# A routed feed-forward kernel over 16 samples: start-up loads, vector order, first routes, broadcast transfers and tail reordered

## What was changed

It has five parts. The loads of sample 3 are issued ahead of the store of sample 0's route, where they stood behind its broadcasts. In block 1 the weighting of block 0 goes ahead of the normalising of sample 2 and of the routing steps of sample 1, which are spread over blocks 1 to 3 in another way. The route of sample 1 is turned in block 4 and kept there. Each broadcast of a route is one transfer with the four heads as an outer dimension, where it was four transfers, and sample 0's first broadcast is split into four groups where it was three. In the tail the projection of sample 14 and the bias of sample 15 come two blocks earlier, and the last projection's matmuls have another order.

```diff
+FIRST_STEPS = {1: (5, 9), 2: (9, 13), 3: (13, 19), 4: (19, 19)}
 STEPS = {5: (0, 3), 6: (3, 4), 7: (4, 5), 0: (5, 8), 1: (8, 10), 2: (10, 13), 3: (13, 15), 4: (15, 19)}
...
+    if p == SAMPLES - 1 and g in (5, 7):
+        return ("project1", p - 1) if g == 5 else (None, None)
...
+def turned_in(k):
+    if k in (0, 4):
+        return k // 4
+    s = k // BLOCKS + 1
+    return s if k % BLOCKS == 5 and s > 1 and real(s) else None
...
-                for a in range(HPT):
-                    first = (c * HPT + a) * EXPERTS
-                    src = route_d[s, first:first + EXPERTS].rearrange("(b e) t -> b (e t)", b=1).to_broadcast([HD, GROUPS * COLS])
-                    sp.dma_start(wb[c][HD * a:HD * (a + 1)].rearrange("p g t -> p (g t)"), src).then_inc(wb_loaded[c], 16)
+                first = c * HPT * EXPERTS
+                rows = route_d[s, first:first + HPT * EXPERTS].rearrange("(a b e) t -> a b (e t)", a=HPT, b=1)
+                sp.dma_start(wb[c][:].rearrange("p g t -> p (g t)"), rows.to_broadcast([HPT, HD, GROUPS * COLS])).then_inc(wb_loaded[c], 16)
...
-                for i, (g, end) in enumerate(((0, 1), (1, 2), (2, GROUPS))):
-                    for a in range(HPT):
...
+                for g in range(GROUPS):
+                    rows = route_d[0, 0:HPT * EXPERTS].rearrange("(a b e) t -> a b (e t)", a=HPT, b=1)
+                    sp.dma_start(wb[0][:, g], rows[:, :, g * COLS:(g + 1) * COLS].to_broadcast([HPT, HD, COLS])).then_inc(wb_group[g], 16)
...
             store_parts(1)
+            load_sample(3)
             store_route(0)
             load_first_wb()
-
             load_wb(0, 1)
-            load_sample(3)
...
-                    if g == 7 and p == SAMPLES - 1:
+                    if g == 5 and p == SAMPLES - 1:
                         bias_residual(p)
...
-                    if g == 5 and real(p + 1):
+                    if g == 5 and p > 0 and real(p + 1):
                         keep_route(p + 1)
                     if k == 1:
-                        choose(1, *STEPS[0])
-                        normalise(2)
-                        choose(1, *STEPS[1])
                         weight(0, 0)
                         weight(0, 1)
-                    elif k > 1 and real(p + 1 + (g > 4)):
+                        normalise(2)
+                    if 0 < k < 5:
+                        choose(1, *FIRST_STEPS[g])
+                    elif k > 4 and real(p + 1 + (g > 4)):
                         choose(p + 1 + (g > 4), *STEPS[g])
+                    if k == 4:
+                        keep_route(1)
...
             def finish_projection():
+                take(("last", 0))
+                pe.wait_ge(summed, SUMS * (CC * SAMPLES - 1))
+                project_last(mixT[(SAMPLES - 1) % 2][:, 0], 0, start=True)
                 pe.wait_ge(weighted, 2 * LAST - 1)
                 for j in range(2):
                     project_last(wout[:, GROUPS - 1, j * TOK:(j + 1) * TOK], 1)
+                for t in range(T2):
+                    pe.wait_ge(last_paired, t + 1)
+                    project_rows(last_pair, t, 1)
                 pe.wait_ge(summed, SUMS * (CC * SAMPLES - 1) + SUMS - 2)
-                project_last(mixT[(SAMPLES - 1) % 2][:, 1], 1)
-                project_last(last_pair, 1, stop=True)
+                for t in range(T2):
+                    project_rows(mixT[(SAMPLES - 1) % 2][:, 1], t, 1, stop=True).then_inc(last_projected, 1)
...
-                else:
-                    take(("last", 0))
-                    pe.wait_ge(summed, SUMS * (CC * SAMPLES - 1))
-                    project_last(mixT[(SAMPLES - 1) % 2][:, 0], 0, start=True)
```

More of the change, by code:

```diff
@@ L99, in ring_order @@
             small(next(uses) % 4, key)
-        if k == 0 or (k % BLOCKS == 5 and real(k // BLOCKS + 1)):
-            key = ("route", 0 if k == 0 else k // BLOCKS + 1)
+        if turned_in(k) is not None:
+            key = ("route", turned_in(k))
             if small_stages(k):
@@ L191, in build @@
         wb_loaded = [sem(f"wb_loaded{i}") for i in range(CC)]
-        wb_group = [sem(f"wb_group{g}") for g in range(3)]
+        wb_group = [sem(f"wb_group{g}") for g in range(GROUPS)]
         emb_loaded = sem("emb_loaded")
@@ L289, in load_wb @@
                     sp.wait_ge(weighted, 2 * k + 2)
-                for a in range(HPT):
-                    first = (c * HPT + a) * EXPERTS
-                    src = route_d[s, first:first + EXPERTS].rearrange("(b e) t -> b (e t)", b=1).to_broadcast([HD, GROUPS * COLS])
-                    sp.dma_start(wb[c][HD * a:HD * (a + 1)].rearrange("p g t -> p (g t)"), src).then_inc(wb_loaded[c], 16)
+                first = c * HPT * EXPERTS
+                rows = route_d[s, first:first + HPT * EXPERTS].rearrange("(a b e) t -> a b (e t)", a=HPT, b=1)
+                sp.dma_start(wb[c][:].rearrange("p g t -> p (g t)"), rows.to_broadcast([HPT, HD, GROUPS * COLS])).then_inc(wb_loaded[c], 16)
             def load_first_wb():
                 sp.wait_ge(route_stored, 16)
-                for i, (g, end) in enumerate(((0, 1), (1, 2), (2, GROUPS))):
-                    for a in range(HPT):
-                        first = a * EXPERTS
-                        src = route_d[0, first + g * GE:first + end * GE].rearrange("(b e) t -> b (e t)", b=1).to_broadcast([HD, (end - g) * COLS])
-                        sp.dma_start(wb[0][HD * a:HD * (a + 1), g:end].rearrange("p g t -> p (g t)"), src).then_inc(wb_group[i], 16)
+                for g in range(GROUPS):
+                    rows = route_d[0, 0:HPT * EXPERTS].rearrange("(a b e) t -> a b (e t)", a=HPT, b=1)
+                    sp.dma_start(wb[0][:, g], rows[:, :, g * COLS:(g + 1) * COLS].to_broadcast([HPT, HD, COLS])).then_inc(wb_group[g], 16)
             def store_out(s):
@@ L675, in weight @@
                 if u == 0 and h == 0:
-                    dve.wait_ge(wb_group[min(g, 2)], 16 * HPT)
+                    dve.wait_ge(wb_group[g], 16)
                 elif g == 0 and h == 0:
-                    dve.wait_ge(wb_loaded[c], 64 * (s + c))
+                    dve.wait_ge(wb_loaded[c], 16 * (s + c))
                 if h == 0 and u > 0:
@@ L844, in project, with project_rows, project_last @@
                 last.then_inc(small_filled[b], 1)
-            def project_last(rows, c, start=False, stop=False):
+            def project_rows(rows, t, c, start=False, stop=False):
+                return nc.tensor.matmul(last_project[t], rows[:, t * P:(t + 1) * P], wo_s[:, c], start=start, stop=stop)
+            def project_last(rows, c, start=False):
                 for t in range(T2):
[L848 to L852, removed]
+                    project_rows(rows, t, c, start=start)
             def finish_projection():
+                take(("last", 0))
+                pe.wait_ge(summed, SUMS * (CC * SAMPLES - 1))
+                project_last(mixT[(SAMPLES - 1) % 2][:, 0], 0, start=True)
                 pe.wait_ge(weighted, 2 * LAST - 1)
@@ L915, in _ @@
                     run(*key)
[L916 to L919, removed]
+                if turned_in(k) is not None:
+                    turn_route(turned_in(k))
             finish_projection()
```

## The program it belongs to

```python
z = relu(x @ down_w[id] + down_b[id])
y = x + z @ up_w[id] + up_b[id]
c = layernorm(y) * ln_g[id] + ln_b[id]
t = (c @ Wm + bm).reshape(-1, 32)              # one row per token and head
w = softmax(t @ expert_emb)                    # 16 experts
topw, topi = top_k(w, 2)
hmid = gelu(einsum('td,edi->tei', t, W1) + b1)
eo = einsum('tei,eio->teo', hmid, W2) + b2     # all experts are computed
comb = (take(eo, topi) * topw).sum(experts)
out = x + comb.reshape(256, 256) @ Wo + bo
```

## Where the time went without the edit

| what | value |
|---|---|
| median of 3 runs | 669.31 us |
| the profiled execution's own time | 668.97 us |
| its span | 667.2 us |
| TensorE matmul busy | 634.7 us (95%) |
| ScalarE busy | 555.3 us (83%) |
| VectorE busy | 536.9 us (80%) |
| GpSimd busy | 401.1 us (60%) |

### Its profile

How to read it: one execution, slowest core, us unless ns; L and a number is a source line. 1 busy time by engine, 2 the same in 40 slices (tenths; PEclk the granted TensorE clock), 3 DMA queues, 4 the chain that set the end, 5 groups by cost and what they waited for, 6 DMA issues and landing times.

```text
span 667.2 us, 14928 instructions
## 1 busy us (share of the span) xinstructions
PE 634.7 (95%) x5740; PEld 403.8 (61%) x5740; DVE 536.9 (80%) x1070; ACT 555.3 (83%) x570; POOL 401.1 (60%) x388
## 2 busy tenths in 40 slices
PE   4667999989999999999999999999999999999998
PEld 2444656656666666666666666666666666665655
DVE  1875688878988989898898989888898988978444
ACT  1463898969898989989898988888988888999994
POOL 2314466646666757666675666667666666666564
PEclk9888999989999999999999999999999999999999
DMA  7669199796949779595968869595886859395940
GB/s 202 194 167 209 40 223 177 180 223 166 224 132 230 189 162 218 144 213 153 221 173 190 216 140 218 142 224 153 204 212 141 182 131 220 92 221 120 210 92 33
DMA packets 39737, 116.48 MB, mean 175 GB/s; under 512 B 5746, under 2 KB 26610, under 8 KB 35442
## 3 DMA queue, kind: packets, MB, share of 16 engines
q1 hardware_dynamic: 39666, 115.52, 73.1%
HBM read 100.82 MB, written 14.68 MB: 173 GB/s over the span
## 4 chain that ended last, share of the span: by engine, by line
PE 84%; DMA 7%; SPq 3%; issue 2%; ACT 2%; DVE 1%; POOL 1%; DVEq 0%; POOLq 0%; ACTq 0%
PE psum L874 34%; PE psum L883 32%; PE psum L842 4%; PE psum L810 4%; PE psum L779 3%; PE psum L824 2%; PE psum L788 2%; DMA xT<-in_xt 2%; DMA wb<-route_scratch 2%; ACT hid L495 1%; DMA route_scratch<-routeT 1%; SPq L265 1%; PE psum L801 1%; SPq L301 1%; DMA parts<-parts_scratch 1%
## 5 line engine op out<-in xcount | busy, mean ns | idle before, releaser
L495 ACT ACTIVATE hid<-psum,b_s 128x1024 f32<-128x1024 f32 x512 | 530.9, 1121 | 70.4 <-PE psum L874 70.4
L403 POOL TENSOR_TENSOR total<-total,wout 128x512 f32<-128x512 f32 x190 | 247.8, 1304 | 152.8 <-DVE wout L684 138.5
L874 PE MATMUL psum<-parts,w_s 128*128 128x512 f32 x1024 | 289.8, 423 | 11.4 <-DVE wout L684 8.9
L684 DVE SCALAR_TENSOR_TENSOR wout<-psum,b_s,wb 128x256 f32<-128x256 f32 x512 | 220.8, 478 | 86.5 <-PE psum L883 82.8
L883 PE MATMUL psum<-hid,w_s 128*32 128x256 f32 x4096 | 249.1, 383 | 0.0
L874 PEld LDWEIGHTS psum<-parts,w_s 128*128 128x128 f32 x1024 | 186.4, 191 | 68.6 <-ACT hid L495 18.0
L883 PEld LDWEIGHTS psum<-hid,w_s 128*32 128x32 f32 x4096 | 120.4, 110 | 114.7 <-ACT hid L495 45.2
L398 POOL TENSOR_TENSOR total<-wout 128x512 f32<-128x512 f32 x32 | 41.3, 1290 | 50.0 <-DVE wout L684 49.8
L810 PE MATMUL psum<-ynT,wm_s 128*128 128x256 f32 x128 | 37.4, 420 | 1.6 <-DVE ldiff L580 1.6
L385 POOL TENSOR_TENSOR lo<-hT,hi 128x256 fp32r<-128x256 f32 x32 | 23.6, 759 | 23.9 <-ACT hi L462 23.4
L842 PE MATMUL psum<-wo_s,mixT 128*128 128x256 f32 x120 | 33.9, 405 | 0.0
(11 more groups left out here) (61 smaller groups left out, 418.4 us busy)
## 6 DMA issues: line engine op xcount, KB each, us to landing
wb<-route_scratch SPq DMA_DIRECT2D x124, 512.0 KB, 8.9
parts<-parts_scratch SPq DMA_DIRECT2D x64, 256.0 KB, 6.3
xT<-in_xt SPq DMA_DIRECT2D x16, 256.0 KB, 12.9
pf<-in_prof SPq DMA_DIRECT2D x16, 256.0 KB, 12.0
xin<-in_x SPq DMA_DIRECT2D x16, 256.0 KB, 13.1
parts_scratch<-hi SPq DMA_DIRECT2D x32, 128.0 KB
parts_scratch<-lo SPq DMA_DIRECT2D x32, 128.0 KB
out_rows<-fin SPq DMA_DIRECT2D x15, 256.0 KB, 5.9
```

What stands on the lines that cost most here:

```text
L403: nc.gpsimd.tensor_tensor(total[:], total[:], wout[:, g, h * HALF:(h + 1) * HALF], ALU.add).then_inc(summed, 1)
L495: nc.scalar.activation(hid[k % 2][:, j], hidden_banks(n), ACT.Gelu, bias=b1_s[:, e:e + 1]).then_inc(gelu_done, 1)
L684: last = nc.vector.scalar_tensor_tensor(out=wout[:, g, at:at + TOK], in0=expert_bank(k, h)[:, j * TOK:(j + 1) * TOK], scalar=b2_s[:, e:e + 1],
L874: last = nc.tensor.matmul(hidden_banks(n)[:, cols], w1_s[:, e], parts[c][:, cols], start=True, stop=True)
```

## Expected

TensorE, never idle from 160 to 640 us, was taken as the bound, so only the ends could move: 3.3 + 4.9 + 2.5 + 2.0 + 0.8 = 13.5 us off 669.3 gives 655.8 us, range 650.5 to 661.

## On the chip

Run time went up by 91.3%.

The kernel went from 669.74 us (median of four runs, 666.48 to 670.67) to 1283.35 us (median of four runs, 1276.22 to 1306.4). The slowest of the four, 1306.4 us with a span of 1304.6 us, is in a slower state and is the profiled one, so the ratio is taken from the other three: 1.913, with a 95% interval from 1.898 to 1.928.

What follows compares the result with a forecast made beforehand.

Steps and rivals of the forecast that it cites:

- the steady stretch: From 160 to 640 us TensorE is never idle and loses no matmul, so time moves only at the two ends.
- The way to the other side: One 2 MB broadcast spread worse over DMA engines, about 1 us late in some 30 half samples: about 686 us; slower 0.03.
- the first term: Block 2's wait for a bank: weighting of block 0 starts from 43.86 us instead of 48.10 us, counted as 3.3 us.
- the third: At 136.5 us the weighting's wait for sample 2's broadcast shrinks, as sample 1's route goes out one block earlier: 2 us.
- no wait for sample 3's loads, full clock after: TensorE's wait for sample 3's loads goes, 4.9 us; hidden tiles and down stage after it no longer slow, 2.5 us.
- tail: At the end, four matmuls of 0.86 us leave the path to the last weighting, covered by VectorE's work: 0.8 us.

## Afterwards

### Why the prediction was wrong

**The measured outcome has one cause.** The kernel went from 669.7 us to 1283.4 us because each broadcast of the routing weights became one transfer whose outermost dimension is 4 heads, and such a transfer uses 4 of the 16 DMA engines. With these broadcasts alone put back to four transfers of 32 partitions, the kernel took 656.5 us. With them alone put into the kernel before, it took 1297.9 us. While the kernel waits for the broadcast, the DMA share is 0.25 with 4 heads outermost and 0.13 with 2 heads outermost, in a kernel that took 1913.3 us. In these waits exactly 4 and exactly 2 DMA packets are under way nearly all the time (97% and 99% of the windows looked at). One transfer of the same 2 MB with 128 partitions outermost, which read one head's rows for all four, landed in 7.1 us, and that kernel took 657.1 us.

This agrees with the Trainium skill, DMA: Bandwidth & Descriptors, section "Why a DMA increments its semaphore by 16 and not by 1". It says that the engines of one transfer number the largest k up to 16 that divides the slowest dimension, leaving out those of size 1, of both access patterns. By that rule 4 and 128 give 4, 2 and 64 give 2, and 32 and 32 give 16; the DMA shares here agree for 4 and 2. The section also has the lowest-numbered engines taken each time. The 0.13 with two transfers in flight shows that both used the same two engines; which two, the trace does not record.

**The step that failed is that the steady stretch was left out of the sum.** The prediction said that from 160 to 640 us TensorE is never idle, that no matmul is taken from there, and so that the time can only move at the two ends. But the change touches a transfer in that stretch. This was put at nothing in the sum, and it was worth 626.9 us (1283.4 us against 656.5 with the broadcasts as four transfers). A broadcast of a half sample can be hidden only within four blocks, about 19 us: its tile becomes free after the half's last weighting, and is wanted four blocks later. Before, the four transfers landed in 8.9 us (median). Afterwards one landing took 41.9 us, and the weighting waited 560.9 us for the broadcasts in all. That an idle-free stretch cannot get faster was right; that it cannot get slower doesn't follow.

**The way to the other side was named, and priced far too low.** The prediction said that one 2 MB broadcast might be spread over the DMA engines worse than four of 512 KB, with 686 us as its time and 0.03 as the chance of a slower kernel. The mechanism was right. The size took it that a landing comes about 1 us late in each of some 30 half samples; it cost about 20 us (626.9 us over 31 half samples). Going from 16 engines to 4 leaves a quarter of the engines, and the DMA share of 0.77 in the steady stretch leaves no room for that. By an estimate from the runs, 4 engines that must move 2.1 MB, plus their part of the other traffic, at the mean 17 GB/s of a busy engine need 39 us per half sample. Four blocks take 19 us.

**The other parts came out near the predicted sum, in part by luck.** They were put at 13.5 us together, and with the broadcasts left as four transfers the kernel is 12.3 us faster (656.5 against 668.8 us). But the first term brought less than nothing, the third twice its size, and about 1 us stood before the new order could act. The terms, read from the starts of the same instructions in the traces of that kernel and of the kernel before:

| term | predicted, us | lead gained in the trace, us |
|---|---|---|
| before the change acts | 0 | 1.06 |
| weighting of block 0 earlier | 3.3 | 0.41, and 1.02 lost again by block 3 |
| no wait for sample 3's loads, full clock after | 4.9 + 2.5 | 7.84 |
| no wait for sample 2's broadcast | 2.0 | 4.00 |
| tail | 0.8 | 0.3 |

- The first term, 3.3 us for an earlier weighting of block 0, was mis-sized. Putting the weighting ahead of the normalising didn't let it start at once: it waited 3.74 us for the broadcast. The loads of sample 3, now ahead, made the store of sample 0's route take 5.21 us where it took 1.72 us, not about 1 us more but 3.5 us more. Hence the weighting began at 46.62 us against 48.10 us. The lead then shrank, as the experts after it took 3.44 us against 2.43 us: the granted clock stood at 0.50 up to about 53 us in both kernels, and the new one had begun its matmuls earlier.
- The wait for the loads of sample 3 is gone, as forecast: its down stage starts right behind the heads stage, at 59.18 us and no longer at 64.66 us. The gain of 7.84 us is near the 7.4 predicted. The load that ended the wait was not the one of 14.04 us that the prediction names, which landed at 62.0 us, but that of the profile's weights, issued last, at about 50.4 us: it took 14.2 us and so landed at 64.6 us. All of these loads moved together, so the size did not suffer.
- The third gap, the wait for the broadcast of sample 2, closed wholly, and was worth 4.0 us and not 2.0. TensorE had been idle for 2.2 us and then slow: the hidden tiles behind the gap took 2.07 us for four matmuls, where eight take 1.87 us at full clock.
- In the tail the four matmuls of 0.86 us did leave the path to the last weighting. They then stood behind it: the matmuls after the last experts took 4.10 us against 3.30 us, so most of the gain was given back.

The lead of 1.06 us is at least by half no gain of the change: 0.56 us of it (31.62 against 31.06 us, at the first hidden tiles) stands before the first changed instruction, the loads issued at 32.92 us. The rest isn't explained. The kernel before varied over 3.5 us among its own runs, and each column of the table rests on one trace, so a term is known to about 1 us at best.

### What to carry to other kernels

Here a transfer's outermost dimension decided how many DMA engines it got: 4 heads got 4, 2 heads got 2. So when four transfers are merged into one, keep a large dimension outermost (32 and 128 partitions were fast here), or keep them apart: four issues of 0.4 us cost nothing beside 4 of 16 engines. Merging can be judged before it is run: divide the bytes by the engines that are left and by the rate per busy engine, and compare with the time in which the transfer is hidden. And a stretch in which the critical engine is never idle bounds only gains; for each transfer that a change reshapes there, ask how much slack it has and what halving its bandwidth would do.

### What the runs showed of the hardware

- In a stretch where everything waits for the broadcast, the DMA share gives the number of its engines: 0.25 for 4, 0.13 for 2. The number of packets under way at once confirms it: exactly 4 in 97% of one such window, exactly 2 in 99% of the other.
- A busy DMA engine moved 14.8 GB/s on average before (115.52 MB over 0.731 x 16 x 667.2 us), 17.0 GB/s with broadcasts on 4 engines, and 19.2 GB/s on 2. These are means over all traffic of a run. That fewer engines at work are the reason is not shown: in the 12 us with 4 at work it was 15.4 GB/s (64 GB/s over 0.26 x 16).
- One broadcast of a single 16 KB block to all 128 partitions (16 experts x 256 tokens x 4 bytes) cost less than four broadcasts of 32 partitions each for the same bytes: the queue's share was 50.3% (21.9 GB/s per busy engine), against 74.1% when four blocks were read. Whether the smaller source or the single transfer does this was not separated. It changed the kernel's time by less than 1 us (657.07 against 656.5), as the transfers were hidden in both.
- In the kernel before, from 33 to 37 us, after the stores of `parts` had been issued and before the next transfer was, the share was already near a quarter, and 4 or 5 packets were under way in 99% of the time:

```profile
33.00:37.00 4.00, 4.00 (x18) 3.46 (x17) 3.01 (x7) 3.31 (x5) 0.81 (x2) 0.65 0.27 96
```

Those stores have the 4 heads outermost as well. That fits the same rule, and it is a likely reason why the store of the route, which follows them, was late once more loads had joined; no run tried it.
